# Ten columns of edge rows by single DMAs instead of seven, loads moved to another queue, and other first and last steps

## The chip, the cores and the metric

The kernel runs on one core of a Trainium2 chip. The metric is the device time of one execution in microseconds. Three runs of the kernel before took 738.48, 739.03 and 739.15 us, a median of 739.03.

## The reference

One layer of a graph network over N = 100,000 nodes of 128 floats and E = 25,000 edges (src, dst), sorted by dst:

```python
edge_input = concatenate([x[src], x[dst]], axis=-1)
h = relu(edge_input @ msg_w1 + msg_b1)
message = h @ msg_w2 + msg_b2
messages = segment_sum(message, dst, N)
u = relu(concatenate([x, messages], axis=-1) @ upd_w1 + upd_b1)
out = layernorm(x + u @ upd_w2 + upd_b2)      # over the 128 features, eps 1e-5
```

The node features, the weights and the result are float32.

## The kernel before

Every node is first computed as if it received no message: 49 groups of 2048 nodes, 16 rows to a partition. Beside them go 49 groups of 512 edges, four columns of 128 edges each. For an edge, the rows of x at its source and at its destination are gathered, the message is computed, the messages of equal destinations are summed by a scan along the edges (`same` holds the flag that an edge has the destination of the one before), and the destination's row is computed again with the sum. Where an edge is the last of its destination, that row is scattered over the row that the node pass has stored; the other edges get a row number far outside the output and are skipped.

Step t (0 to 49) handles node group t, edge group t - 1 and the normalisation of what step t - 1 left. The order on each engine is written out by hand in a function `step(t)` for TensorE (L524), ScalarE (L635) and VectorE (L767). TensorE transposes 128x128 blocks into `turned_ps` (L440); ScalarE copies them out (L585) and VectorE computes the low part of a split into two factors (L697, `low_part`); three products make the hidden layer (L445, L446, L448); ScalarE applies the ReLU (L593, L599, L618); TensorE multiplies by `w_out` (L480) on top of a bias product (L467); VectorE adds x (L713) and takes statistics (L718). Normalisation is scale and shift per block of 128 columns, 15 of the 20 blocks on ScalarE (L611, in the four runs of `ACT_RUNS`), five on VectorE (L738). `deviation` (L605) is the square root ahead of it.

DMA is issued from four places.

- GpSimd (L919 on) issues indirect DMAs of 128 rows each: four for the sources of a group (`gather_src`) and four for its destinations (`gather_dst`), into rings of 8 groups (`AHEAD`), and four scatters for a group that is finished (`scatter_group`). A pair of groups is scattered in every second round, 7 groups (`LATE`) behind the gathers; the rest follows after the last gather. A scatter waits until the group is normalised (`dve_normed`) and the node group after it is stored (`z_stored`); the last two groups wait for the last store. The edge rows stand in a ring of 10 groups (`EDGE_RING`). The first two groups (`FIRST`) take their row numbers from lists loaded directly; the others wait for tables that are made by turning the lists on TensorE (`turn_lists`, L506) and converting them on VectorE (`make_tables`, L825).
- SyncE (L278 on) loads x for the nodes (`load_x`, L280), the flags (`load_same`, L287), stores the results (`store`, L298), and brings seven of the source columns row by row: for groups 6, 12, ..., 42 the fourth source column is spread over the six steps before, in parts of 24 or 20 rows. The row numbers of a part are read into registers by one load (`load_numbers`, L310), and then each row is one DMA of 512 B (`rows_by_row`, L316) whose address is made from the register. The last column, of 40 edges, comes this way too.
- ScalarE issues at the start the lists of the first groups (L678), and at the end 20 of the last 40 rows that are scattered one by one (`scatter_last_rows`, L257); SyncE does the other 20. The numbers of these rows are loaded there (L261).

In each round SyncE does: `load_x(t + 3)`, in every second round `load_same(t + 1)`, the rows of this round, a wait until node group t - 2 is normalised, the numbers of the next round, and the store of node group t - 2.

Of the kernel before, what the change touches and what calls it, by code (L numbers as in the profile page):

```python
# [11 lines left out]
I32 = mybir.dt.int32  # L12

# [9 lines left out]
EDGE_RING = 10  # L23
LATE = 7
# [3 lines left out]
FIRST = 2  # L28


BY_ROW_STEPS = (24, 20, 24, 20, 20, 20)
BY_ROW_LAST = 42
# [8 lines left out]
def gnn_resnorm(nc, x, src, dst, msg_w1, msg_b1, msg_w2, msg_b2, upd_w1, upd_b1, upd_w2, upd_b2, out):  # L41
# [17 lines left out]
    assert 0 < REST_ROWS <= 2 * BY_ROW_STEPS[1] and sum(BY_ROW_STEPS) == P  # L59
    BY_ROW = [g for g in range(len(BY_ROW_STEPS), BY_ROW_LAST + 1, len(BY_ROW_STEPS))]  # L60
    assert BY_ROW[-1] <= BY_ROW_LAST and BY_ROW_LAST + 4 < GROUPS - 1
    assert E % SPLIT == 0 and N < FAR

# [33 lines left out]
    with ExitStack() as ctx:  # L97
# [26 lines left out]
        b_split = sb("b_split", [1, 3, QUAD, P], BF16)  # L124
# [19 lines left out]

        out_rows = sb("out_rows", [REST, P], I32)
        same_rows_f = sb("same_rows_f", [REST, P])
# [23 lines left out]
        def early(tile, q, n, dt):  # L170
# [39 lines left out]
        same_rows_made, out_rows_made, sp_scattered, act_scattered = (  # L210
            sem(n) for n in ("same_rows_made", "out_rows_made", "sp_scattered", "act_scattered"))
# [45 lines left out]
        def scatter_last_rows(eng, kind, first, n, done):  # L257

            eng.wait_ge(out_rows_made, 1)
            c, g = COLS - 1, GROUPS - 1  # L260
            _, index = nc.values_load_multi_w_load_instructions(  # L261
                out_rows[c % P:c % P + 1, first:first + n], engines=[kind],
                min_val=0, max_val=N - 1, skip_runtime_bounds_check_because="what lies outside of the output is skipped")
            eng.wait_ge(dve_normed, g + 2)
            eng.wait_ge(z_stored[g % RING], stored(g))
            for p, i in enumerate(index):
                eng.dma_start(out[bass.ds(i, 1), :], edge_z[first + p:first + p + 1, g % EDGE_RING, QUAD - 1, :],
                              bounds_check="skip_entire_dma").then_inc(done, 16)
# [10 lines left out]
        def _(sp):  # L279
# [7 lines left out]
            def load_same(g):  # L287

                q, n = g % RING, min(2, GROUPS - g)
                wait(sp, sum_done, g - RING + 2)  # L290
                row = goes_on[EDGES * g:EDGES * (g + n)].rearrange("(a w) -> a w", a=1).partition_broadcast(P)
                sp.dma_start(same[:, q:q + n, :].rearrange("p g w -> p (g w)"), row).then_inc(same_in[q // 2], 16)

# [16 lines left out]
            def load_numbers(c, what, first, n):  # L310
                _, index = nc.values_load_multi_w_load_instructions(
                    list_rows[c % P:c % P + 1, c // P, what, first:first + n], engines=[mybir.EngineType.SP],
                    min_val=0, max_val=N - 1, skip_runtime_bounds_check_because="it is the number of a row of x")
                return index

            def rows_by_row(to, index, first, done):  # L316
                for p, i in enumerate(index):
                    sp.dma_start(to[first + p:first + p + 1, :], x[bass.ds(i, 1), :]).then_inc(done, 16)

            def numbers_of(t):  # L320

                for k, g in enumerate(BY_ROW):
                    part = t - (g - len(BY_ROW_STEPS))
                    if 0 <= part < len(BY_ROW_STEPS):
                        first = sum(BY_ROW_STEPS[:part])
                        index = load_numbers(QUAD * g + QUAD - 1, SRC, first, BY_ROW_STEPS[part])
                        return src_x[:, g % AHEAD, QUAD - 1, :], index, first, src_by_row[k % 2], g if part == 0 else None, "src"
                part, g = t - BY_ROW_LAST, GROUPS - 1
                if 0 <= part < 4:
                    half = REST_ROWS // 2  # L330
                    to, what, name = (src_x, SRC, "src") if part < 2 else (dst_x, DST, "dst")
                    index = load_numbers(COLS - 1, what, part % 2 * half, REST_ROWS - half if part % 2 else half)
                    return to[:, g % AHEAD, QUAD - 1, :], index, part % 2 * half, rest_by_row, g if part % 2 == 0 else None, name
# [44 lines left out]
            for k in range(3):  # L378
                sp.dma_start(b_parts[k:k + 1, :], b_split[:, k, :, :].rearrange("a q f -> a (q f)")).then_inc(parts_in, 16)
# [710 lines left out]
```

## Time and profile before

| | us |
|---|---|
| plain runs, median | 739.03 |
| profiled execution | 740.22 |
| its span, from the first to the last instruction | 738.6 |
| granted TensorE clock, mean | 0.986 |

The profile is taken from one execution. Its parts used below are the page's busy shares, groups of instructions by line (count, busy time, mean duration, and the idle time before them with what ended it), timelines of one engine (start, duration, idle before), and the durations of one line's instructions. An engine's name with a q (SPq, ACTq) is its sequencer, whose register operations, loads and DMA issues do not count as busy. A number of instructions in one row (x9) is a run of equal ones, with the time from the first's start to the last's end. DMA is busy at 0.5 to 0.7 of its 16 engines in most of the page's slices.

### The profile page before, as it was taken

To read this page: it belongs to the slowest core of one execution; us is meant where nothing else is said; L and a number is where in the kernel's file an instruction comes from. 1 tells how busy PE (TensorE), PEld (TensorE's weight loads), DVE (VectorE), ACT (ScalarE), POOL (GpSimd) and SP (SyncE) were. 2 spreads that over 40 slices of the span, in tenths; PEclk is the share of its full clock that TensorE was granted. 3 is DMA by queue.
4 is the path that set the end of the run, shared out by engine and by line. 5 is a ranking of instruction groups with operands and counts; after the bars stand their busy time and mean duration, and the time that the engine had idled before them with its cause. 6 is when DMAs were issued, how large, how long until landed. Compare 5 with 4: busy or idle time off the path is not lost. (4 is left out here: it accounts for less than half of the span.)

```text
span 738.6 us, 17776 instructions
## 1 busy us (share of the span) xinstructions
PE 697.9 (94%) x4521; PEld 581.6 (79%) x4521; DVE 686.0 (93%) x1507; ACT 652.9 (88%) x1429; POOL 557.0 (75%) x589
## 2 busy tenths in 40 slices
PE   1999999999999999999999999999999999999960
PEld 1788888888888888888888888888888888888840
DVE  4799999999999999999999999999999999999961
ACT  1699999999999999999999999999999999999971
POOL 6777777777777777777777777777777777777776
PEclk9999999999999999999999999999999999999995
DMA  5755675665665665675575666576476566563332
GB/s 157 250 171 178 203 260 183 226 231 192 219 230 185 229 225 179 215 244 180 195 251 194 206 228 205 167 253 222 165 241 221 177 233 234 169 239 115 130 137 99
DMA packets 43069, 148.44 MB, mean 201 GB/s; under 512 B 15275, under 2 KB 18030, under 8 KB 30425
## 3 DMA queue, kind: packets, MB, share of 16 engines
q1 hardware_dynamic: 22323, 110.88, 41.2%
q0 software_dynamic: 18496, 36.40, 18.1%
q8 instruction: 37, 0.61, 0.3%
q14 instruction: 65, 0.53, 0.2%
q10 hardware_dynamic: 2148, 0.02, 0.2%
HBM read 84.71 MB, written 64.25 MB: 202 GB/s over the span
## 5 line engine op out<-in xcount | busy, mean ns | idle before, releaser
L611 ACT ACTIVATE node_z<-node_z,shift,scale 128x128 f32<-128x128 f32 x735 | 303.3, 489 | 0.0
L949 POOL DMA_INDIRECT out<-edge_z,out_t x195 | 190.7, 978 | 60.0 <-issue 58.6
L923 POOL DMA_INDIRECT dst_x<-in_x,dst_t x187 | 177.3, 948 | 57.1 <-issue 54.6
L923 POOL DMA_INDIRECT src_x<-in_x,src_t x180 | 171.7, 954 | 54.9 <-issue 51.9
L480 PEld LDWEIGHTS out_ps<-w_out,node_u 128*128 128x128 f32 x1568 | 206.7, 192 | 6.8 <-ACT node_u L593 0.7
L480 PE MATMUL out_ps<-w_out,node_u 128*128 128x128 f32 x1568 | 206.8, 275 | 0.1
L718 DVE BATCH_NORM_STATS2 stats<-node_z 128x6 f32<-128x256 f32 x392 | 149.8, 424 | 1.8
L697 DVE TENSOR_TENSOR node_xT<-turned_ps,node_xT 128x512 fp32r<-128x512 f32 x196 | 134.5, 686 | 9.1 <-ACT node_xT L585 2.6
L593 ACT ACTIVATE node_u<-pre_ps,b_u 128x512 f32<-128x512 f32 x196 | 133.9, 683 | 4.2 <-PE pre_ps L448 4.0
L713 DVE TENSOR_TENSOR node_z<-out_ps,node_x 128x512 f32<-128x512 f32 x196 | 133.2, 680 | 2.3 <-PE out_ps L480 2.2
L585 ACT ACTIVATE node_xT<-turned_ps 128x512 fp32r<-128x512 f32 x196 | 115.1, 587 | 7.3 <-PE turned_ps L440 7.3
L440 PE MATMUL turned_ps<-ident,node_x 128*128 128x128 f32 x784 | 118.5, 274 | 0.0
L445 PE MATMUL pre_ps<-node_xT,upd_parts 128*128 128x512 f32 x196 | 114.2, 583 | 0.0
L440 PEld LDWEIGHTS turned_ps<-ident,node_x 128*128 128x128 f32 x784 | 97.2, 142 | 16.6 <-issue 0.2
L467 PE MATMUL out_ps<-b_parts,ones 128*128 128x512 bf16 x245 | 93.9, 383 | 0.0
L448 PE MATMUL pre_ps<-node_xT,upd_parts 128*128 128x512 f32 x196 | 82.8, 422 | 0.3 <-DVE node_xT L697 0.2
L446 PE MATMUL pre_ps<-node_xT,upd_parts 128*128 128x512 f32 x196 | 77.3, 394 | 0.0
L757 DVE TENSOR_TENSOR_SCAN summed<-same,summed,edge_ps 128x512 f32<-128x512 bf16 x48 | 60.6, 1262 | 3.3 <-ACT edge_ps L622 3.3
L599 ACT ACTIVATE edge_u<-edge_pre,b_u 128x512 f32<-128x512 f32 x49 | 35.5, 725 | 29.9 <-DVE edge_pre L765 29.3
L738 DVE TENSOR_SCALAR edge_z<-edge_z,scale,shift 128x128 f32<-128x128 f32 x196 | 59.8, 358 | 0.0
L480 PE MATMUL out_ps<-w_out,edge_u 128*128 128x128 f32 x392 | 52.0, 276 | 4.0 <-ACT edge_u L599 4.0
L448 PEld LDWEIGHTS pre_ps<-node_xT,upd_parts 128*128 128x128 f32 x196 | 37.0, 189 | 23.2 <-DVE node_xT L697 16.9
(97 smaller groups left out, 968.6 us busy)
## 6 DMA issues: line engine op xcount, KB each, us to landing
node_x<-in_x SPq DMA_DIRECT2D x49, 1024.0 KB
out<-node_z SPq DMA_DIRECT2D x48, 1024.0 KB
src_x<-in_x SPq DMA_DIRECT2D x936, 0.5 KB
same<-goes_on SPq DMA_DIRECT2D x24, 256.0 KB
out<-edge_z,out_t POOLq DMA_INDIRECT x195
dst_x<-in_x,dst_t POOLq DMA_INDIRECT x187
src_x<-in_x,src_t POOLq DMA_INDIRECT x180
out<-node_z SPq DMA_DIRECT2D x1, 832.0 KB
```

The source lines that it names most:

```text
L440: c = pe.transpose(turned_ps[:, bank, j * P:(j + 1) * P], rows[:, q, first + j, :], ident[:, :])
L445: pe.matmul(to, weight[LOW], xT[:, HIGH, :], start=start, stop=False)
L448: return pe.matmul(to, weight[HIGH], xT[:, LOW, :], start=False, stop=stop)
L480: y = pe.matmul(out_ps[:, bank, j * P:(j + 1) * P], u[:, j * P:(j + 1) * P], w_out[:, :], start=False, stop=(j == QUAD - 1), skip_group_ch ...
L585: act.activation(to, turned_ps[:, place % 2, :], ACT.Copy).then_inc(turn_copied, 1)
L593: act.activation(node_u[:, k % 2, :], pre_ps[:, k % 2, :], ACT.Relu, bias=b_u[:, :]).then_inc(u_done, 1)
L611: scaled = act.activation(z, z, ACT.Identity, bias=shift[:, t % 2, b:b + 1], scale=scale[:, t % 2, b:b + 1])
L697: dve.tensor_tensor(to[:, LOW, :], turned_ps[:, place % 2, :], to[:, HIGH, :], ALU.subtract).then_inc(low_made, 1)
L713: dve.tensor_tensor(z, out_ps[:, place % 2, :].rearrange("p (j f) -> p j f", j=QUAD), rows, ALU.add).then_inc(z_done, 1)
L718: s = dve.bn_stats(stats[:, t % 2, b0 + j:b0 + j + 2, :].rearrange("p b s -> p (b s)"), z[:, j:j + 2, :].rearrange("p b f -> p f b"))
L923: pool.indirect_dma_start(to[:, j, :], None, x[:, :], bass.IndirectOffsetOnAxis(ap=index[:, c + j:c + j + 1], axis=0)).then_inc(done, 16)
L949: pool.indirect_dma_start(out[:, :], bass.IndirectOffsetOnAxis(ap=index[:, j:j + 1], axis=0), rows[:, j, :], None, bounds_check=N - 1, oob ...
```

## The change

- Ten source columns come row by row instead of seven, for groups 5, 9, 14, 18, 23, 27, 32, 36, 41 and 45. Each is cut into nine half steps of 14 or 15 rows, two half steps to a round of SyncE, each with its own load of numbers. The last column's 40 + 40 rows follow as eight half steps of 10.
- The row numbers are multiplied by the 512 bytes of a row once on VectorE (`make_list_at`, and a third operation in `make_out_rows`), and the DMAs address x and out as bytes.
- `load_x(t + 3)` and `load_same` are issued by ScalarE in its step t, between the message bias and the fourth node ReLU; the x of groups 0 to 2 stays on SyncE.
- The edge ring has 14 groups; scatters run nine groups behind, in lumps of four groups.
- First step: three groups have lists of their own; TensorE turns the first two node blocks ahead of the lists; VectorE computes the first low part ahead of the tables; the bias parts are copied once, and repeated four times by the DMA.
- Last step: of the last node group, VectorE normalises five blocks (`ACT_RUNS[2]`), and ScalarE the last four (`ACT_RUNS[3]`) at the end of step 49, ahead of the last edge ReLU. The numbers of the last rows are loaded ahead of their waits.

```diff
--- before.py
+++ after.py
...
@@ -20,16 +21,18 @@
...
 AHEAD = 8
-EDGE_RING = 10
-LATE = 7
+EDGE_RING = 14
+LATE = 9
+
+LUMP = 4
 EPS = 1e-5
...
-FIRST = 2
-
-
-BY_ROW_STEPS = (24, 20, 24, 20, 20, 20)
-BY_ROW_LAST = 42
+FIRST = 3
+
+
+HALVES = (15, 14, 14, 14, 14, 14, 14, 14, 15)
+BY_ROW_COLUMNS = 10
@@ -56,10 +59,13 @@
...
     REST_ROWS = E - P * (COLS - 1)
-    assert 0 < REST_ROWS <= 2 * BY_ROW_STEPS[1] and sum(BY_ROW_STEPS) == P
-    BY_ROW = [g for g in range(len(BY_ROW_STEPS), BY_ROW_LAST + 1, len(BY_ROW_STEPS))]
-    assert BY_ROW[-1] <= BY_ROW_LAST and BY_ROW_LAST + 4 < GROUPS - 1
+    BY_ROW = [(len(HALVES) * (k + 1) - 1) // 2 + 1 for k in range(BY_ROW_COLUMNS)]
+    REST_HALF = len(HALVES) * BY_ROW_COLUMNS
+    assert sum(HALVES) == P and REST_HALF + 8 <= 2 * GROUPS and REST_ROWS % 4 == 0
     assert E % SPLIT == 0 and N < FAR
+    ROW = 4 * D
+
+    x_bytes, out_bytes = (rows.rearrange("n f -> (n f)").bitcast(U8) for rows in (x, out))
...
...
@@ -254,17 +263,22 @@
...
-        def scatter_last_rows(eng, kind, first, n, done):
-
+        def last_numbers(eng, kind, first, n):
             eng.wait_ge(out_rows_made, 1)
-            c, g = COLS - 1, GROUPS - 1
+            c = COLS - 1
             _, index = nc.values_load_multi_w_load_instructions(
                 out_rows[c % P:c % P + 1, first:first + n], engines=[kind],
-                min_val=0, max_val=N - 1, skip_runtime_bounds_check_because="what lies outside of the output is skipped")
+                min_val=0, max_val=ROW * (N - 1), skip_runtime_bounds_check_because="what lies outside of the output is skipped")
+            return index
+
+        def scatter_last_rows(eng, index, first, done):
+
+            g = GROUPS - 1
             eng.wait_ge(dve_normed, g + 2)
...
             for p, i in enumerate(index):
-                eng.dma_start(out[bass.ds(i, 1), :], edge_z[first + p:first + p + 1, g % EDGE_RING, QUAD - 1, :],
+                eng.dma_start(out_bytes[bass.ds(i, ROW)].rearrange("(a f) -> a f", a=1),
+                              edge_z[first + p:first + p + 1, g % EDGE_RING, QUAD - 1, :].bitcast(U8),
                               bounds_check="skip_entire_dma").then_inc(done, 16)
...
...
@@ -309,40 +316,39 @@
...
                 _, index = nc.values_load_multi_w_load_instructions(
-                    list_rows[c % P:c % P + 1, c // P, what, first:first + n], engines=[mybir.EngineType.SP],
-                    min_val=0, max_val=N - 1, skip_runtime_bounds_check_because="it is the number of a row of x")
+                    list_at[c % P:c % P + 1, c // P, what, first:first + n], engines=[mybir.EngineType.SP],
+                    min_val=0, max_val=ROW * (N - 1), skip_runtime_bounds_check_because="a row of x begins there")
                 return index
...
                 for p, i in enumerate(index):
-                    sp.dma_start(to[first + p:first + p + 1, :], x[bass.ds(i, 1), :]).then_inc(done, 16)
+                    sp.dma_start(to[first + p:first + p + 1, :].bitcast(U8),
+                                 x_bytes[bass.ds(i, ROW)].rearrange("(a f) -> a f", a=1)).then_inc(done, 16)
...
-                for k, g in enumerate(BY_ROW):
-                    part = t - (g - len(BY_ROW_STEPS))
-                    if 0 <= part < len(BY_ROW_STEPS):
-                        first = sum(BY_ROW_STEPS[:part])
-                        index = load_numbers(QUAD * g + QUAD - 1, SRC, first, BY_ROW_STEPS[part])
-                        return src_x[:, g % AHEAD, QUAD - 1, :], index, first, src_by_row[k % 2], g if part == 0 else None, "src"
-                part, g = t - BY_ROW_LAST, GROUPS - 1
-                if 0 <= part < 4:
-                    half = REST_ROWS // 2
-                    to, what, name = (src_x, SRC, "src") if part < 2 else (dst_x, DST, "dst")
-                    index = load_numbers(COLS - 1, what, part % 2 * half, REST_ROWS - half if part % 2 else half)
-                    return to[:, g % AHEAD, QUAD - 1, :], index, part % 2 * half, rest_by_row, g if part % 2 == 0 else None, name
-                return None
-
-            def gather_by_row(rows):
-                if rows is None:
-                    return
-                to, index, first, done, new, name = rows
-                if new is not None and new >= AHEAD and name == "src":
-
-                    sp.wait_ge(turned, turn_place[new - AHEAD + 1, "src"] + 1)
-                if new is not None and name == "dst":
-                    sp.wait_ge(z_done, out_place[new - AHEAD + 1, "edge"] + 1)
-                rows_by_row(to, index, first, done)
+                parts = []
+                for h in (2 * t, 2 * t + 1):
+                    k, part = divmod(h, len(HALVES))
+                    if k < BY_ROW_COLUMNS:
+                        g, first, n, what = BY_ROW[k], sum(HALVES[:part]), HALVES[part], SRC
+                    elif REST_HALF <= h < REST_HALF + 8:
+                        k, g, n = None, GROUPS - 1, REST_ROWS // 4
+                        first, what = (h - REST_HALF) % 4 * n, SRC if h < REST_HALF + 4 else DST
+                    else:
+                        continue
+                    parts.append((k, g, what, first, load_numbers(QUAD * g + QUAD - 1 if k is not None else COLS - 1, what, first, n)))
+                return parts
+
+            def gather_by_row(parts):
+                for k, g, what, first, index in parts:
+                    if first == 0 and what == SRC and g >= AHEAD:
+
+                        sp.wait_ge(turned, turn_place[g - AHEAD + 1, "src"] + 1)
+                    if first == 0 and what == DST:
+                        sp.wait_ge(z_done, out_place[g - AHEAD + 1, "edge"] + 1)
+                    to = (src_x if what == SRC else dst_x)[:, g % AHEAD, QUAD - 1, :]
+                    rows_by_row(to, index, first, rest_by_row if k is None else src_by_row[k % 2])
...
...
@@ -387,24 +394,20 @@
...
                 sp.dma_start(last_dst[:, :], dst_pad[1:E_PAD + 1].rearrange("(a g w) -> a g w", a=1, w=EDGES)[:, :, EDGES - 1]).then_inc(last_dst_in, 16)
-            sp.wait_ge(goes_on_out, 16)
-            load_same(0)
             load_x(2)
-            sp.wait_ge(lists_in, 16 * 6)
+            sp.wait_ge(list_at_made, 2)
             rows = numbers_of(0)
             for t in range(STEPS + 2):
-                if has_nodes(t + 3):
-                    load_x(t + 3)
-                if (t + 1) % 2 == 0 and 2 <= t + 1 < GROUPS:
-                    load_same(t + 1)
                 gather_by_row(rows)
+                if t == STEPS + 1:
+                    half = REST_ROWS // 2
+                    last_rows = last_numbers(sp, mybir.EngineType.SP, 0, half)
                 if has_nodes(t - 2):
...
                     store(t - 2)
-            half = REST_ROWS // 2
-            scatter_last_rows(sp, mybir.EngineType.SP, 0, half, sp_scattered)
+            scatter_last_rows(sp, last_rows, 0, sp_scattered)
             for q in range(RING):
...
@@ -523,11 +526,12 @@
...
                 nodes, edges = has_nodes(t), has_edges(t)
-                if nodes:
+
+                if nodes and t:
                     turn(t, 0)
...
                     rows_out(t - 1, 3)
-                if nodes:
+                if nodes and t:
                     turn(t, 1)
...
@@ -563,6 +567,8 @@
...
             pe.wait_ge(ident_made, 2)
+            turn(0, 0)
+            turn(0, 1)
             turn_lists()
...
@@ -584,6 +590,20 @@
...
+            def load_x(t):
+                q = t % RING
+                if t >= RING:
+                    act.wait_ge(z_done, out_place[t - RING, 3] + 1)
+                rows = x[first_node(t):first_node(t) + NODES, :].rearrange("(p j) f -> p j f", j=ROWS)
+                act.dma_start(node_x[:, q], rows).then_inc(x_in[q], 16)
+
+            def load_same(g):
+
+                q, n = g % RING, min(2, GROUPS - g)
+                wait(act, sum_done, g - RING + 2)
+                row = goes_on[EDGES * g:EDGES * (g + n)].rearrange("(a w) -> a w", a=1).partition_broadcast(P)
+                act.dma_start(same[:, q:q + n, :].rearrange("p g w -> p (g w)"), row).then_inc(same_in[q // 2], 16)
+
             def node_relu(t, k):
...
@@ -667,10 +687,20 @@
...
                     message_bias(t)
+                if t == 0:
+                    act.wait_ge(goes_on_out, 16)
+                    load_same(0)
+                if has_nodes(t + 3):
+                    load_x(t + 3)
+                if (t + 1) % 2 == 0 and 2 <= t + 1 < GROUPS:
+                    load_same(t + 1)
                 if nodes:
...
                     normalise(t - 1, ACT_RUNS[1])
+                if t == GROUPS:
+
+                    normalise(GROUPS - 1, ACT_RUNS[3], last=True)
...
@@ -682,10 +712,9 @@
...
             edge_relu(GROUPS)
-            normalise(GROUPS - 1, ACT_RUNS[2])
-            normalise(GROUPS - 1, ACT_RUNS[3], last=True)
             deviation(GROUPS)
-            scatter_last_rows(act, mybir.EngineType.Activation, REST_ROWS // 2, REST_ROWS - REST_ROWS // 2, act_scattered)
+            last_rows = last_numbers(act, mybir.EngineType.Activation, REST_ROWS // 2, REST_ROWS - REST_ROWS // 2)
+            scatter_last_rows(act, last_rows, REST_ROWS // 2, act_scattered)
...
...
@@ -795,6 +825,7 @@
...
                     normalise_first(t - 1)
+                    normalise(t - 1, ACT_RUNS[2])
                     normalise_second(t - 1)
...
@@ -822,10 +853,12 @@
...
-            def make_tables():
+            def cast_lists():
                 dve.wait_ge(lists_in, 16 * 6)
...
                 dve.tensor_copy(list_rows_f[0:REST, 1, :, :], list_rows[0:REST, 1, :, :]).then_inc(lists_f, 1)
+
+            def make_tables():
                 dve.wait_ge(lists_turned, 2)
...
@@ -842,7 +875,14 @@
...
                 dve.wait_ge(same_rows_made, 1)
-                dve.scalar_tensor_tensor(out_rows[:, :], same_rows_f[:, :], float(FAR), last[:, DST, :], ALU.mult, ALU.add).then_inc(out_rows_made, 1)
+                dve.scalar_tensor_tensor(out_rows_f[:, :], same_rows_f[:, :], float(FAR), last[:, DST, :], ALU.mult, ALU.add).then_inc(out_rows_f_made, 1)
+                dve.wait_ge(out_rows_f_made, 1)
+                dve.tensor_scalar(out_rows[:, :], out_rows_f[:, :], float(ROW), None, ALU.mult).then_inc(out_rows_made, 1)
+
+            def make_list_at():
+                dve.wait_ge(lists_f, 2)
+                for k, n in ((0, P), (1, REST)):
+                    dve.tensor_scalar(list_at[0:n, k, :, :], list_rows_f[0:n, k, SRC:DST + 1, :], float(ROW), None, ALU.mult).then_inc(list_at_made, 1)
...
...
@@ -1036,11 +1077,10 @@
...
                 gather_dst(g)
-
-                if g > LATE and (g - LATE) % 2 == 1:
-                    scatter_group(g - LATE - 1)
-                    scatter_group(g - LATE)
-            for g in range((GROUPS - LATE) // 2 * 2, GROUPS):
+                if g > LATE and (g - LATE) % LUMP == LUMP - 1:
+                    for k in range(g - LATE - LUMP + 1, g - LATE + 1):
+                        scatter_group(k)
+            for g in range((GROUPS - LATE) // LUMP * LUMP, GROUPS):
                 scatter_group(g)
...
```

## Rows read from the trace of the kernel before

**Rows 1.** the page, part 1: busy us, share of span, instructions

```profile
PE 697.9 (94%) x4521; PEld 581.6 (79%) x4521; DVE 686.0 (93%) x1507; ACT 652.9 (88%) x1429; POOL 557.0 (75%) x589
```

**Rows 2.** groups by line, GpSimd: busy us, mean ns | idle before, releasers

```profile
L949 POOL DMA_INDIRECT out<-edge_z,out_t x195 | 190.7, 978 | 60.0 <-issue 58.6 <-DMA out<-node_z 1.4
L923 POOL DMA_INDIRECT dst_x<-in_x,dst_t x187 | 177.3, 948 | 57.1 <-issue 54.6 <-DVE node_z L713 1.5 <-DVE edge_z L713 0.6
L923 POOL DMA_INDIRECT src_x<-in_x,src_t x180 | 171.7, 954 | 54.9 <-issue 51.9 <-PE turned_ps L440 3.1
```

**Rows 3.** GpSimd: timeline of the tail, then durations of L949 (min/median/max ns)

```profile
725.86 0.97 POOL L949 DMA_INDIRECT out<-edge_z,out_t  x1 [0.30 <-issue]
727.66 0.97 POOL L949 DMA_INDIRECT out<-edge_z,out_t  x1 [0.83 <-DMA out<-node_z]
...
735.32 0.97 POOL L949 DMA_INDIRECT out<-edge_z,out_t  x1 [0.30 <-issue]
...
L949 POOL DMA_INDIRECT out<-edge_z,out_t x195: 967/972/1074, 93.8 to 735.3; - x195
```

**Rows 4.** timelines of one step in the middle: ScalarE, TensorE, VectorE

```profile
351.12 0.68 ACT L593 ACTIVATE node_u<-pre_ps,b_u 128x512 f32<-128x512 f32 x1
...
352.46 0.59 ACT L585 ACTIVATE node_xT<-turned_ps 128x512 fp32r<-128x512 f32 x1
...
352.19 1.05 PE L480 MATMUL out_ps<-w_out,node_u 128*128 128x128 f32 x8
...
353.51 0.68 DVE L697 TENSOR_TENSOR node_xT<-turned_ps,node_xT 128x512 fp32r<-128x512 f32 x1
...
367.61 0.68 DVE L697 TENSOR_TENSOR node_xT<-turned_ps,node_xT 128x512 fp32r<-128x512 f32 x1
```

**Rows 5.** the last steps: timelines of ScalarE and VectorE, then the sequencers' instructions

```profile
718.52 0.72 ACT L599 ACTIVATE edge_u<-edge_pre,b_u 128x512 f32<-128x512 f32 x1 [1.32 <-DVE edge_pre L765]
719.15 3.55 ACT L611 ACTIVATE node_z<-node_z,shift,scale 128x128 f32<-128x128 f32 x9
722.61 0.28 ACT L605 ACTIVATE std<-stats,eps 128x4 f32<-128x4 f32 x1
727.00 7.82 ACTq L267 DMA_DIRECT2D out<-edge_z  x20
...
716.43 1.28 DVE L757 TENSOR_TENSOR_SCAN summed<-same,summed,edge_ps 128x512 f32<-128x512 bf16 x1 [3.30 <-ACT edge_ps L622]
...
723.34 1.11 DVE L738 TENSOR_SCALAR edge_z<-edge_z,scale,shift 128x128 f32<-128x128 f32 x4
...
L261 ACTq TENSOR_LOAD <-out_rows x1: 1450/1450/1450, 722.1 to 722.1; - x1
...
L308 SPq DMA_DIRECT2D out<-node_z x48: 332/374/381, 77.9 to 722.7; - x48
```

**Rows 6.** the start: timeline of TensorE

```profile
15.12 0.44 PE L510 MATMUL edge_ps<-ident,list_rows_f 128*128 128x128 f32 x1 [8.98 <-DVE list_rows_f L828]
...
17.87 0.79 PE L445 MATMUL pre_ps<-node_xT,upd_parts 128*128 128x512 f32 x1
```

**Rows 7.** SyncE: durations by line (min/median/max ns), then timeline of one step

```profile
L318 SPq FUSED_REGOPS  x976: 37/37/51, 28.3 to 659.8; - x196
L318 SPq MOVE src_x<-in_x x936: 29/29/39, 28.4 to 631.7; - x188
L318 SPq DMA_DIRECT2D src_x<-in_x x936: 224/228/1053, 28.5 to 631.8; - x188
...
L311 SPq TENSOR_LOAD <-list_rows x46: 1380/1456/1797, 26.2 to 645.4; - x46
...
L285 SPq DMA_DIRECT2D node_x<-in_x x49: 333/365/1045, 4.7 to 650.7; - x49
...
L292 SPq DMA_DIRECT2D same<-goes_on x25: 323/456/1959, 25.4 to 676.8; - x25
...
355.37 10.10 SPq L318 DMA_DIRECT2D src_x<-in_x  x24
```

More of the change, by code:

```diff
@@ L12 @@
 I32 = mybir.dt.int32
+U8 = mybir.dt.uint8
 P = 128
@@ L123, in gnn_resnorm @@
         b_row = sb("b_row", [1, 3, P])
-        b_split = sb("b_split", [1, 3, QUAD, P], BF16)
+        b_split = sb("b_split", [1, 3, P], BF16)
         b_parts = sb("b_parts", [P, W], BF16)
@@ L143, in gnn_resnorm @@
         list_rows_f = sb("list_rows_f", [P, 2, 3, P])
+        list_at = sb("list_at", [P, 2, 2, P], I32)
         out_rows = sb("out_rows", [REST, P], I32)
-        same_rows_f = sb("same_rows_f", [REST, P])
+        same_rows_f, out_rows_f = sb("same_rows_f", [REST, P]), sb("out_rows_f", [REST, P])
         node_xT = sb("node_xT", [P, 2, 2, W], F32R)
@@ L209, in gnn_resnorm @@
         src_by_row, rest_by_row = sems("src_by_row", 2), sem("rest_by_row")
-        same_rows_made, out_rows_made, sp_scattered, act_scattered = (
-            sem(n) for n in ("same_rows_made", "out_rows_made", "sp_scattered", "act_scattered"))
+        list_at_made, same_rows_made, out_rows_f_made, out_rows_made, sp_scattered, act_scattered = (
+            sem(n) for n in ("list_at_made", "same_rows_made", "out_rows_f_made", "out_rows_made", "sp_scattered",
+                             "act_scattered"))
         turned, turn_copied = sem("turned"), sem("turn_copied")
@@ L285, in load_x @@
                 sp.dma_start(node_x[:, q], rows).then_inc(x_in[q], 16)
[L287 to L292, printed above, removed]
             def normed(t):
@@ L378, in _ @@
             for k in range(3):
-                sp.dma_start(b_parts[k:k + 1, :], b_split[:, k, :, :].rearrange("a q f -> a (q f)")).then_inc(parts_in, 16)
+                part = b_split[:, k, :].rearrange("a (q f) -> a q f", q=1).to_broadcast([1, QUAD, P])
+                sp.dma_start(b_parts[k:k + 1, :].rearrange("a (q f) -> a q f", q=QUAD), part).then_inc(parts_in, 16)
             sp.dma_start(all_before[:, :], whole(dst_pad[0:E_PAD])).then_inc(before_in, 16)
@@ L768, in step @@
                 nodes, edges = has_nodes(t), has_edges(t)
-                if nodes:
+                if nodes and t:
                     low_part(t, 0)
@@ L900, in _ @@
                     dve.wait_ge(rest_made, k)
-                for j in range(QUAD):
-                    c = dve.tensor_copy(b_split[:, k, j:j + 1, :], part)
-                c.then_inc(split_made, 1)
+                dve.tensor_copy(b_split[:, k:k + 1, :], part).then_inc(split_made, 1)
                 if k < 2:
                     dve.wait_ge(split_made, k + 1)
-                    dve.tensor_tensor(b_row[:, k + 1:k + 2, :], part, b_split[:, k, 0:1, :], ALU.subtract).then_inc(rest_made, 1)
+                    dve.tensor_tensor(b_row[:, k + 1:k + 2, :], part, b_split[:, k:k + 1, :], ALU.subtract).then_inc(rest_made, 1)
             weights_low_part(0, upd1_parts, w_upd1, upd1_in, 16)
+            cast_lists()
+            low_part(0, 0)
             make_tables()
+            make_list_at()
             for t in range(STEPS):
```

## The prediction

> **What bounds the kernel now.** I read the page's busy shares first, then the groups by line for GpSimd, then the end of the timeline, then one step in the middle. The shares [rows 1] name the wrong engine: TensorE shows 94%, VectorE 93%, ScalarE 88%, GpSimd only 75%. But GpSimd's row counts only the 0.95 us of an indirect DMA, and the groups [rows 2] show 0.30 us of "issue" before each: 190.7 + 60.0 us for 195 scatters, 177.3 + 57.1 for 187 destination gathers, 171.7 + 54.9 for 180 source gathers, together 711.7 us. With 16 more for the first two groups at (177.3 + 57.1)/187 = 1.253 us each that is 732 us, in a stretch that starts at 4 us and ends with the last scatter at 735.32 + 0.97 = 736.3 [rows 3]. GpSimd never rests. The one hole in the tail is before 727.66, where it waited 0.83 instead of 0.30 us for the store of the last nodes; the next six follow at (735.32 - 727.66)/6 = 1.277 us. From its last scatter to the end of the span are 738.6 - 736.3 = 2.3 us of landing and drain.
>
> Compute is a second limit, nearly as late. A step repeats at 367.61 - 353.51 = 14.10 us on VectorE [rows 4], which has hardly a hole; GpSimd's share of a step is 8 x 1.253 + 4 x 1.277 - 1.253/6 = 14.9 us, so it sets the end, and only 10 us of tail separate the two: VectorE ends at 723.34 + 1.11 = 724.45 [rows 5]. What ties them is that the last two groups' scatters wait for the last store (issued 722.7, landed about 726.9).
>
> **The change, part by part.**
>
> *Three more columns by row.* Seven columns become ten, so 578 indirect DMAs become 575. Each is one source gather of 1.26 us ((171.7 + 54.9)/180), and GpSimd has no slack to swallow it: -3.8 us.
>
> *The tail.* ScalarE stood 1.32 us before the last edge ReLU at 718.52, and only behind it ran nine blocks for 3.55 us, at whose end the last store could start [rows 5]. Now VectorE takes five of the nine, inside its own hole of 3.30 us before 716.43 (at 1.11/4 us a block: 1.4 us), and ScalarE runs the other four ahead of that ReLU: from 717.20 for 4/9 x 3.55 = 1.6 us, to 718.8. The store starts 3.9 us earlier and lands about 723.0. The ReLU starts 0.3 us later, but the nine blocks no longer stand before the deviation at 722.61, so VectorE still ends near 724.3. GpSimd reaches group 47 at 725.86 + 1.27 - 3.8 = 723.3: its hole of 0.53 us closes. -0.5 us. The last 40 rows, now from SP and ScalarE at 727.00 for 7.8 us, start near 724.4 and take less each; they end by 732, before GpSimd, and earn nothing. Group 48 needs VectorE's end (724.3) at 728.4: no wait.
>
> *Start.* TensorE waited 8.98 us for the lists at 15.12, and its first product came at 17.87 [rows 6]. Now the two first turns stand ahead of the lists, VectorE makes nine casts fewer, and the first low part stands ahead of five table operations. I take 2.5 us of earlier compute, between 0 and 17.87 - 15.12 plus a little, 3.5. It moves no indirect DMA of GpSimd, whose first 16 run from lists of their own (24 now, for three groups of edges instead of two). So it earns nothing at the end; it is a reserve: the last store would land near 720.5, 2.8 us before GpSimd asks for it.
>
> *SP.* A row costs it a fused register operation (37 ns), a move (29) and the DMA (228) [rows 7], and with gaps 10.10/24 = 0.42 us. Ten columns in nine half steps are 1280/45 = 28.4 rows a step instead of 20 to 24, and two loads of numbers instead of one, 1.46 us each. At 0.42: 28.4 x 0.42 + 2.92 + 0.37 (store) = 15.2 us, more than the 14.10 of a step. But a byte address leaves nothing to multiply, VectorE does it once for all. I take it that the fused operation and its gap go (37 ns and a third of the 126 ns of gaps): 0.34 us. Then 9.7 + 2.9 + 0.4 = 13.0 us, 1.1 below the step. SP also loses the loads of x and flags and the wait for them. The break-even is (14.10 - 3.29)/28.4 = 0.38 us a row. In this term I chose, since no row shows a byte-addressed DMA; the ends are 0.27 and 0.42.
>
> *x and flags on ScalarE's queue.* 0.365 us (x), every step, and 0.456 us (flags), every second [rows 7], before the fourth node ReLU. Does ScalarE pay? The tail shows its sequencer running ahead: the load of out_rows begins at 722.1, though it stands behind the deviation that the engine starts only at 722.61, while blocks are still running to 722.70 [rows 5]. So the issue of x lies beside the message bias and costs nothing; with the flags behind it (0.82 us) some tenths may stick out. Cover: the ReLU at 351.12 ends 351.80 and TensorE uses it at 352.19 (0.39 us); the next copy ends at 353.05 and VectorE takes it at 353.51 (0.46 us) [rows 4]. I take 0 to 0.1 us in 24 steps, below 2.5 us in all, and the reserve of the start takes it. Ends: nothing, and the whole 0.82 us.
>
> *Lumps of four, scatters nine groups behind, a ring of 14.* The number of scatters stays. Gathers run further ahead (51 scatters instead of 35 behind the last gather, by the code), so TensorE is less likely to wait. The buffer that a gather writes was left eight groups before, some 30 us before GpSimd gets there. A few hundredths fewer per change of kind: 0 to -0.5 us; I take 0.
>
> A row in the profile speaks of the shared port: one scatter took 1074 ns where the median is 972 [rows 3], at 723.2, when VectorE ran four scale-and-shift blocks of 128x128 [rows 5]. The change adds five such blocks and two conversions of the lists: 0.1 us each at most, 0.3 in all, which I add. The Trainium skill ("SBUF — State Buffer", section "Who interferes with whom") says that a two-port VectorE operation locks GpSimd out of writing descriptors for the whole instruction. By that rule each of the seven would cost up to its own length, some 2 us in all if every one met a descriptor write; the row shows 0.1 us for four, and the sum goes by the row.
>
> **Sum.** -3.8 - 0.5 + 0.3 = -4.0 us; span 738.6 -> 734.6. The profiled execution took 740.22 us, 1.2 more than the median of 739.03 of the three plain runs; I subtract from the median: 735.0 us.
>
> **Rivals.**
> A. SP becomes the bound. If the byte address saves nothing (0.42 us a row), SP falls 1.1 us behind in each of 45 steps, 50 us; columns are finished some 1.8 steps, 25 us, before their use, so from step 25 or so TensorE waits for rows, and the end comes 25 us later: about 760 us. Decides at 0.38 us a row. For it: the DMA alone is 228 of 294 ns and stays. Against: the fused operation has only the address to make.
> B. ScalarE pays for its issues. If nothing is hidden, 0.82 us in 24 steps less 0.39 of cover, 24 x 0.43 = 10.3 us of compute, less the 2.8 us reserve: 7.5 us on 735.0, 742.5 us. For it: it has only 12% of idle time [rows 1], and VectorE, which waits for its copies, none. Against: the load at 722.1.
> C. The tail does not move: the store of the last nodes still lands near 726.9 because something else holds it (SP's queue, the compute start not earlier and steps 0.1 us longer). Then GpSimd's 3.8 us turn into a wait at group 47: 738.5 us, no change.
> D. The indirect DMAs get cheaper too (less switching, fewer other DMAs before them): 0.5 to 1 us more, 734.
>
> **How the numbers follow.** Forecast 0.66, D 0.07, B in part (736 to 737.5) 0.07, B in full 0.05, C 0.07, A 0.08. The likeliest, 735.0, has a range of its own of 734.2 to 736. The range for 8 in 10 reaches from 733.6 to 738.3. What can be told from no change is 0.2%, 1.5 us: faster is the forecast, D and partial B, 0.80; same is C, 0.07; slower is A and full B, 0.13.
>
> **What would show it.** 575 indirect DMAs, still without holes, at 1.25 and 1.28 us; no hole before group 47; the last store issued near 716 to 719; rows on SP at 0.34 us with no fused operation; the step at 14.1 us; first product near 15.4. Wrong would be: a wait of TensorE for src_x, a store that is issued later with each step, a wait of GpSimd for a store, or a step longer than 14.15 us.

## The result and the profile after

The changed kernel takes 862.91 us, median of 6 runs (861.97 to 865.42), against 738.95 us of the kernel before beside it: a ratio of 1.1685, 95% interval 1.1673 to 1.1696. The prediction was 735.0 us and faster. It is wrong by 128 us and in sign.

The waits of the profile after name it (engine, line, releaser: us in total, times, longest us):

```profile
POOL out L990 <- issue: 179.3, 190, 12.2
ACT edge_h L638 <- PE edge_ps L451: 120.6, 49, 5.9
DVE node_z L742 <- DMA out<-node_z: 105.9, 42, 5.3
PEld edge_ps L451 <- DVE src_xT L726: 92.5, 41, 4.9
```

The first line holds the 0.3 us before every scatter too. VectorE waits in 42 steps, 2.5 us on average, for a DMA out<-node_z: the first sum with x of a node group may not overwrite a slot of the ring of four before the result in it is stored. Before, no such wait is among the large ones. TensorE and ScalarE then wait for VectorE. GpSimd's idle time before its scatters grew from the 60 us of [rows 2] to 187 us; in the middle it stood 8.97 us before the four scatters of one group. By the code these also wait for a store, though the profile calls the wait "issue":

```profile
352.97 0.97 POOL L990 DMA_INDIRECT out<-edge_z,out_t  x1 [8.97 <-issue]
...
351.75 0.69 DVE L742 TENSOR_TENSOR node_z<-out_ps,node_x 128x512 f32<-128x512 f32 x1 [3.34 <-DMA out<-node_z]
```

Stores come from SyncE, so its queue is the next view. One round of it, and the durations by line (ns, min/median/max), the counterparts of [rows 7]:

```profile
347.86 0.37 SPq L315 DMA_DIRECT2D out<-node_z  x1
348.33 10.51 SPq L325 DMA_DIRECT2D src_x<-in_x  x28
365.31 0.38 SPq L315 DMA_DIRECT2D out<-node_z  x1
...
L325 SPq MOVE src_x<-in_x x1320: 29/29/39, 26.5 to 808.7; - x189
L325 SPq DMA_DIRECT2D src_x<-in_x x1320: 227/228/1430, 26.6 to 808.7; - x189
...
L318 SPq TENSOR_LOAD <-list_at x98: 1140/3054/3593, 21.8 to 822.3; - x98
```

A round lasts 365.31 - 347.86 = 17.45 us, against a step of 14.10. The 28 rows end at 358.84, at 10.51/28 = 0.375 us each, and there is no fused operation any more: that part came nearly as expected. Behind them, up to the next store, stand 6.47 us with two loads of row numbers. A load of 14 or 15 numbers takes 3.05 us; before, one of 20 or 24 took 1.46. With 48 rounds of 17.4 us SyncE has no time to wait for anybody: in its own list of waits the store's wait for ScalarE is 9.4 us, two times, where it was 48.6 us before. The steps of the whole kernel follow it. (The mean granted TensorE clock was 0.950, against 0.986 before. TensorE has no part in SyncE's round, so I take this as following from the waits; no run tests it by itself.)

### The profile page after: what moved, and what is told of

Read it like the earlier page. It is cut to its first block and busy times, and to the rows that moved or that the text cites. A ratio compares the mean times of both kernels' runs of the same rounds, so it can differ in the third digit from the quotient of the medians.

```text
span 861.0 us, 17493 instructions
## 1 busy us (share of the span) xinstructions
PE 745.3 (87%) x4440; PEld 601.9 (70%) x4521; DVE 690.0 (80%) x1506; ACT 659.2 (77%) x1424; POOL 552.6 (64%) x586
## 5 line engine op out<-in xcount | busy, mean ns | idle before, releaser
L483 PEld LDWEIGHTS out_ps<-w_out,node_u 128*128 128x128 f32 x1568 | 218.6, 202 | 9.6 <-ACT node_u L613 1.0
L483 PE MATMUL out_ps<-w_out,node_u 128*128 128x128 f32 x1568 | 217.0, 284 | 5.3 <-issue 1.5
L964 POOL DMA_INDIRECT dst_x<-in_x,dst_t x183 | 173.1, 946 | 55.8 <-issue 54.3
L964 POOL DMA_INDIRECT src_x<-in_x,src_t x173 | 164.4, 950 | 52.7 <-issue 50.9
L443 PE MATMUL turned_ps<-ident,node_x 128*128 128x128 f32 x784 | 126.8, 288 | 4.6 <-DMA node_x<-in_x 4.6
L638 ACT ACTIVATE edge_h<-edge_ps,b_h 128x512 f32<-128x512 f32 x49 | 33.7, 688 | 120.6 <-PE edge_ps L451 120.6
L443 PEld LDWEIGHTS turned_ps<-ident,node_x 128*128 128x128 f32 x784 | 103.5, 149 | 22.0 <-issue 7.9
L451 PE MATMUL edge_ps<-src_xT,msg_parts 128*128 128x512 f32 x49 | 25.3, 516 | 74.8 <-DVE src_xT L726 74.6
L451 PEld LDWEIGHTS edge_ps<-src_xT,msg_parts 128*128 128x128 f32 x49 | 9.6, 196 | 93.0 <-DVE src_xT L726 92.5
L470 PE MATMUL out_ps<-b_parts,ones 128*128 128x512 bf16 x164 | 66.0, 403 | 0.0
```

The costliest lines, as they stand in the source:

```text
L443: c = pe.transpose(turned_ps[:, bank, j * P:(j + 1) * P], rows[:, q, first + j, :], ident[:, :])
L451: return pe.matmul(to, weight[HIGH], xT[:, LOW, :], start=False, stop=stop)
L483: y = pe.matmul(out_ps[:, bank, j * P:(j + 1) * P], u[:, j * P:(j + 1) * P], w_out[:, :], start=False, stop=(j == QUAD - 1), skip_group_ch ...
L964: pool.indirect_dma_start(to[:, j, :], None, x[:, :], bass.IndirectOffsetOnAxis(ap=index[:, c + j:c + j + 1], axis=0)).then_inc(done, 16)
```

## Experiments

**Why are the loads slow?** In the kernel before the parts of a column begin at 0, 24, 44, 68, 88 and 108, all multiples of four. After, they begin at 0, 15, 29, 43, ..., 113, and none but the first is one. The last column's parts of ten give both kinds: the loads that begin at 0 and 20 take 1.14 to 1.29 us, those that begin at 10 and 30 take 2.1 to 2.2. Here are two of them, one of each kind:

```profile
L318 SPq TENSOR_LOAD <-list_at x2: 1151/1680/2208, 797.6 to 798.8; - x2
```

Theory A: the start decides. Rivals: two loads in a row or the new queue beside them (B), or the odd count (C).

First, all parts cut so that they begin at multiples of four:

```diff
-HALVES = (15, 14, 14, 14, 14, 14, 14, 14, 15)
+HALVES = (16, 16, 12, 16, 12, 16, 12, 16, 12)
...
-                        k, g, n = None, GROUPS - 1, REST_ROWS // 4
...
+                        k, g = None, GROUPS - 1
+                        first, n = ((0, 12), (12, 8), (20, 12), (32, 8))[(h - REST_HALF) % 4]
...
```

> The kernel after, with each part of a column cut so that its row numbers begin at a multiple of four in the list: HALVES = (16, 16, 12, 16, 12, 16, 12, 16, 12), and the last column's parts of 12, 8, 12 and 8 rows. Rows, DMAs and the count of loads stay. Theory A (a load of numbers is slow, 3.1 us instead of 1.5, where it begins off a multiple of four numbers, 16 bytes): each load takes 1.2 to 1.5 us, SP's round 13 us, a step 14.1 us as before, and the sum of the prediction holds: 733 to 737 us. Theory B (the loads are slow because there are two in a row, or because ScalarE's queue now moves x beside them): loads stay at 3.1 us and the time at 860.

742.92 us (740.58 to 745.15), ratio 1.0053 (1.0035 to 1.0070). 120 of the 124 us are gone, by another cut of the same rows. Then nearly the same counts, but 8 bytes off:

```diff
-HALVES = (15, 14, 14, 14, 14, 14, 14, 14, 15)
+HALVES = (14, 16, 12, 16, 12, 16, 12, 16, 14)
```

> The kernel after with HALVES = (14, 16, 12, 16, 12, 16, 12, 16, 14): the counts are nearly those of the aligned version, but all parts but the first begin 2 numbers (8 bytes) behind a multiple of four. Theory A, in the form that 16 bytes matter: loads of 12 to 16 numbers at 2.5 to 3.3 us, time 845 to 870. In the form that 8 bytes are enough: 1.5 us and 735. If only odd counts were slow (theory C): 1.5 us and 735 too.

864.48 us, in one run. Against the aligned version, the second load of a round takes 2.56 instead of 0.77 us for 12 numbers and 3.39 instead of 1.01 for 16 (medians). Eight bytes of alignment don't help. Then the change's own parts, with a load that begins at the multiple of four below:

```diff
+                more = first % 4
...
-                    list_at[c % P:c % P + 1, c // P, what, first:first + n]
+                    list_at[c % P:c % P + 1, c // P, what, first - more:first + n]
...
-                return index
+                return index[more:]
```

> The kernel after with its own parts of 15 and 14 rows; each load begins at the multiple of four below the part's first number and the registers in front are not used, so it reads 14 to 18 numbers, mostly odd or uneven counts. Theory A: loads at 1.3 to 1.6 us, time 733 to 738. Theory C (the count decides, not the start): loads stay near 3 us, time near 860.

741.41 us (737.91 to 746.05), ratio 1.0037 (1.0010 to 1.0063). Each load reads up to three numbers more and takes half the time. This separates the start from the count: C is out as the cause of the 3 us. The count still matters a little. In this run, among the loads that stand second in their round, the median for 15 numbers is 1.41 us, for 17 it is 1.25 and for 16 only 1.01. One of 15 and one of 16:

```profile
L319 SPq TENSOR_LOAD <-list_at x1: 1382/1382/1382, 119.8 to 119.8; - x1
L319 SPq TENSOR_LOAD <-list_at x1: 1012/1012/1012, 134.1 to 134.1; - x1
```

Last, the kernel before, its one load a round moved off by one number:

```diff
-BY_ROW_STEPS = (24, 20, 24, 20, 20, 20)
+BY_ROW_STEPS = (25, 20, 24, 20, 20, 19)
```

> The kernel before with BY_ROW_STEPS = (25, 20, 24, 20, 20, 19): one load a round, one queue, parts that begin 1 number behind a multiple of four. Theory A: 0.2 us a number, so the loads of parts that begin off take 3.9 to 5 us instead of 1.5, SP's round becomes 8.6 + 4.4 + 1.2 = 14.2 us and more with its waits, and the time is 740 to 775. Theory B: loads at 1.5 us and 739.

803.74 us, in one run: two numbers in a constant make the kernel before 65 us slower, with one load a round and nothing new on ScalarE's queue. B is out as well. My upper end of 775 was too low, by the rows: in its long rounds 24 rows take 10.51 us (0.44 each) where I had added 8.6, while the load behind them takes 4.35, near the 4.4 that I had. The loads in the four kernels, in this order (x98 or x46; ns min/median/max):

```profile
L318 SPq TENSOR_LOAD <-list_at x98: 529/988/1292, 21.8 to 692.7; - x98
```

```profile
L318 SPq TENSOR_LOAD <-list_at x98: 1138/2937/3987, 23.0 to 825.3; - x98
```

```profile
L319 SPq TENSOR_LOAD <-list_at x98: 761/1406/1775, 21.5 to 693.9; - x98
```

```profile
L311 SPq TENSOR_LOAD <-list_rows x46: 1380/4333/5403, 26.7 to 717.7; - x46
```

Off a multiple of four a number costs about 0.2 us (4.33 us for 20, 3.05 for 14 or 15, 2.2 for 10), on it about 0.06 to 0.13 (0.99 for 12 or 16, 1.41 for 15 to 17, 1.46 for 20 or 24, 1.14 to 1.29 for 10). What in the load makes this so, no run shows. And one load does not fit: SyncE's load of the first 20 of the last rows' numbers (`out_rows`) begins at 0 and takes 3.0 to 3.3 us in every kernel here, the one before included, while ScalarE's load of the 20 behind them takes 1.4 to 1.6. In the aligned version:

```profile
L269 SPq TENSOR_LOAD <-out_rows x1: 3101/3101/3101, 725.4 to 725.4; - x1
L269 ACTq TENSOR_LOAD <-out_rows x1: 1475/1475/1475, 728.5 to 728.5; - x1
```

So for the lists a start off a multiple of four is shown to be the cause, but it is not the only thing that can make a load this slow; the other stays open. It happens once, at the end.

**Where are the 8 us between 743 and the 735 predicted?** The aligned version's timeline of ScalarE, in a step with flags:

```profile
350.93 0.33 ACTq L599 DMA_DIRECT2D node_x<-in_x  x1
351.12 0.64 ACT L643 ACTIVATE edge_ps<-edge_ps,b_fold 128x512 f32<-128x512 f32 x1
351.30 1.21 ACTq L606 DMA_DIRECT2D same<-goes_on  x1
352.61 0.69 ACT L614 ACTIVATE node_u<-pre_ps,b_u 128x512 f32<-128x512 f32 x1 [0.85 <-issue]
...
724.94 0.71 ACT L620 ACTIVATE edge_u<-edge_pre,b_u 128x512 f32<-128x512 f32 x1
```

The issue of x lies beside the message bias, as predicted. The flags' issue right behind it takes 1.21 us instead of 0.4, and the ReLU stands 0.85 us for it. The list of the node ReLUs' waits for issue comes to 10.9 us, 15 times:

```profile
ACT node_u L614 <- issue: 10.9, 15, 1.0
```

The last edge ReLU comes at 724.94 instead of the 718.52 of [rows 5]: the reserve of the start is spent and 6 us more. So GpSimd now waits for the store ahead of the scatters of group 46:

```profile
723.96 0.97 POOL L991 DMA_INDIRECT out<-edge_z,out_t  x1 [7.79 <-issue]
```

Three runs on that, all on the aligned version: the flags on SyncE behind its rows, both loads on SyncE, and the flags on ScalarE's queue in another place (behind the five blocks in the middle of the step).

```diff
+                if (t + 1) % 2 == 0 and 2 <= t + 1 < GROUPS:     # SyncE, behind gather_by_row(rows)
+                    load_same(t + 1)
...
```

> The aligned version with the flags issued by SyncE again (behind its rows of the round), x still by ScalarE. Theory D (the aligned version lost 6 us of compute up to step 49 because the flags' issue stands right behind that of x on ScalarE's queue, takes up to 1.3 us there and holds the fourth node ReLU back by 0.85 us in every second step): the ReLU's wait for issue goes, steps 14.1 us, the last store near 719, GpSimd without the hole of 7.8 us before 723.96; 734 to 736 us. Theory E (the compute time was lost elsewhere, to x on that queue or to more traffic beside it): 740 to 743.

736.32 us (734.64 to 739.02), ratio 0.9971 (0.9956 to 0.9986).

```diff
+                if has_nodes(t + 3):     # SyncE, ahead of gather_by_row(rows)
+                    load_x(t + 3)
...
```

> The aligned version with x and flags both on SyncE as before. SyncE's round becomes 28.4 rows at 0.36 us, two loads at 1.0, x 0.4, flags 0.25, store 0.4 and the wait of x for VectorE: 13.5 to 15 us against a step of 14.1. Theory D: ScalarE free of issues, so 734 to 737 if SyncE keeps pace; if the wait for VectorE inside the round makes it late, stores come later with each step and the time is 738 to 760.

738.48 us (736.24 to 740.45), ratio 0.9993 (0.9983 to 1.0004): within 0.2% of the kernel before. x on SyncE, ahead of the rows, costs about 2 us again, though the two intervals just touch; the profile shows GpSimd with a hole of 4.48 us before the scatters of group 46.

```diff
                     normalise(t - 2, ACT_RUNS[2])
+                if t % 2 == 1 and t + 1 < GROUPS:     # ScalarE
+                    load_same(t + 1)
...
```

> The aligned version with the flags still on ScalarE's queue, but issued behind the five blocks in the middle of its step, where 2 us of blocks are queued in front of the next wait. Theory D: the issue is 0.4 us again, as x is ten us away, and lies beside the blocks; 734 to 736 us. If ScalarE's sequencer is not far enough ahead there, up to 0.4 us in every second step come back: 738.

736.13 us (734.40 to 737.45), ratio 0.9953 (0.9935 to 0.9972). Theory D holds for both: it is the place behind x that costs 7 us, not the queue. The flags' issue in its new place takes 0.33 us, 4.9 us behind that of x:

```profile
364.71 0.34 ACTq L599 DMA_DIRECT2D node_x<-in_x  x1
...
369.60 0.33 ACTq L606 DMA_DIRECT2D same<-goes_on  x1
```

The version with the flags on SyncE ends like this (timeline of GpSimd, then ScalarE and the waits of ScalarE for issue):

```profile
717.76 0.97 POOL L990 DMA_INDIRECT out<-edge_z,out_t  x1 [1.80 <-issue]
...
722.86 1.03 POOL L990 DMA_INDIRECT out<-edge_z,out_t  x1 [0.30 <-issue]
...
730.59 0.97 POOL L990 DMA_INDIRECT out<-edge_z,out_t  x1 [0.30 <-issue]
...
716.97 0.71 ACT L624 ACTIVATE edge_u<-edge_pre,b_u 128x512 f32<-128x512 f32 x1
...
ACT edge_u L624 <- issue: 0.6, 1, 0.6
```

The last indirect DMA ends at 731.56, where [rows 3] had 736.3; its span is 734.2 us, where the prediction had 734.6. The last store is issued at 717.1, inside the 716 to 719 of the prediction.

**Are the terms of the sum right?** On that version (736.32 us) one part at a time was undone.

```diff
-BY_ROW_COLUMNS = 10
+BY_ROW_COLUMNS = 7
...
-    REST_HALF = len(HALVES) * BY_ROW_COLUMNS
+    REST_HALF = len(HALVES) * 10
```

> The version with aligned parts and the flags on SyncE, but with seven columns by row instead of ten (groups 5 to 32), so 578 indirect DMAs. If GpSimd's serial work is what the end hangs on, 3 x 1.26 = 3.8 us are added to it, less the 1.8 us that it waited for the store of the node group before: 2 us more than with ten columns, about 738. If the end hangs on the compute alone, no change, 736.

737.28 us (736.93 to 737.69), ratio 0.9982 (0.9973 to 0.9991). The medians lie 1.0 us apart, which is not clear of noise (0.9971 and 0.9982, and the intervals overlap), but it is well short of 3.8. The traces point to the reason: with seven columns GpSimd has no hole before group 46, and with ten it stands there for 1.80 us, so part of its gain goes into a wait for the compute.

```diff
-                if t == GROUPS:
-                    normalise(GROUPS - 1, ACT_RUNS[3], last=True)
...
             edge_relu(GROUPS)
+            normalise(GROUPS - 1, ACT_RUNS[2])
+            normalise(GROUPS - 1, ACT_RUNS[3], last=True)
...
```

> The same version with the last step as before: ScalarE normalises nine blocks of the last node group behind the last edge ReLU, VectorE none of them. By the prediction the last store is issued 3.6 us later and GpSimd waits that long before the last seven scatters, less what slack it had there: 737 to 740 against 736.

738.92 us (738.12 to 739.96), ratio 1.0006 (0.9997 to 1.0015): 2.6 us for the last step, clear of noise. With that step as before, the ten columns and the rest gain nothing over the kernel before, which is what rival C said would happen if the tail did not move. The hole is where it was predicted, before group 47:

```profile
725.60 0.99 POOL L988 DMA_INDIRECT out<-edge_z,out_t  x1 [3.63 <-issue]
```

The lists ahead of the first node blocks, and the tables ahead of the first low part:

```diff
+            turn_lists()
             turn(0, 0)
             turn(0, 1)
-            turn_lists()
```

> The same version with the lists turned ahead of the first node blocks and the tables made ahead of the first low part. Compute begins 1 to 2 us later. By the prediction this is a reserve and moves the end by less than that; as the version has no reserve left (GpSimd waits 1.8 us for the store of the node group 47), I expect the whole of it now: 737 to 738.

737.33 us (736.63 to 738.15), ratio 0.9980 (0.9971 to 0.9989): 1.0 us by the medians, again not clear of noise. In the profiles its first product comes at 18.43 instead of 16.49, and GpSimd's hole before group 46 is 4.22 us instead of 1.80, so the later start does reach the end. The rows addressed by number again:

```diff
...
-                    sp.dma_start(to[first + p:first + p + 1, :].bitcast(U8),
-                                 x_bytes[bass.ds(i, ROW)].rearrange("(a f) -> a f", a=1)).then_inc(done, 16)
+                    sp.dma_start(to[first + p:first + p + 1, :], x[bass.ds(i, 1), :]).then_inc(done, 16)
```

> The same version with the rows addressed by their number again (a fused register operation a row, SyncE), still ten columns in nine half steps and two loads a round. A row costs 0.40 to 0.42 us instead of 0.36, a round of SyncE 11.7 + 2.0 + 0.6 = 14.3 us against a step of 14.1: it begins to be late at the last columns, 736 to 745. If the fused operation were hidden under the DMA's issue, 736 and 0.36 us a row.

809.81 us (806.98 to 810.85), ratio 1.0954 (1.0938 to 1.0970). The direction was foreseen, the size not. Two rounds of it, 0.45 and 0.47 us a row:

```profile
341.25 0.37 SPq L322 DMA_DIRECT2D out<-node_z  x1
341.81 12.65 SPq L332 DMA_DIRECT2D src_x<-in_x  x28
356.63 0.38 SPq L322 DMA_DIRECT2D out<-node_z  x1
357.20 13.03 SPq L332 DMA_DIRECT2D src_x<-in_x  x28
```

and one of the version with bytes, 0.35 us a row, the shortest of four:

```profile
352.11 0.37 SPq L322 DMA_DIRECT2D out<-node_z  x1
352.58 9.83 SPq L332 DMA_DIRECT2D src_x<-in_x  x28
364.52 0.37 SPq L322 DMA_DIRECT2D out<-node_z  x1
```

Over the four rounds of 28 rows that begin between 338 and 389 us, 28 rows take 12.7 us with the fused operation (12.41 to 13.03) and 10.5 without it (9.83 to 11.17): 0.45 against 0.37 us a row, so the operation of 37 ns costs about 0.08. The round with it is 15.2 to 16.1 us, longer than a step of 14.1, and the time follows. With bytes SyncE has room and waits for the normalisation. Without the byte address ten columns make this kernel 10% slower: this is the part of the change that the rest rests on.

**One try at more.** ScalarE's last four blocks of node group 47 ahead of the deviation, for an earlier store:

```diff
                     normalise(t - 2, ACT_RUNS[2])
+                if t == GROUPS:
+                    normalise(t - 2, ACT_RUNS[3], last=True)
...
-                if has_nodes(t - 2):
+                if has_nodes(t - 2) and t < GROUPS:
                     normalise(t - 2, ACT_RUNS[3], last=True)
```

> The version with aligned parts and the flags on SyncE, and in step 49 ScalarE runs the last four blocks of node group 47 right behind the five before them, ahead of the deviation and of the source copy. The store of node group 47 starts 2 to 2.7 us earlier, so GpSimd's wait of 1.8 us before the scatters of edge group 46 goes; the source copy starts 0.7 us later, and with it the end of the compute and the last store. If the end hangs on GpSimd: 1 us less than the 736.3 of the version without it. If it hangs on the last store: up to 0.7 us more.

737.48 us (735.12 to 738.29), ratio 0.9978 (0.9968 to 0.9987). The hole before group 46 is gone, but one of 1.48 us stands before group 47, for VectorE's blocks of edge_z. Nothing is gained. The best versions of this study are the two with the flags away from x, 736.1 and 736.3 us, 0.3 to 0.5% below the kernel before.

## Why the prediction was wrong

- *Loads of numbers on SyncE: wrong, and this is the step that failed.* "two loads of numbers instead of one, 1.46 us each" took the price from [rows 7], where all parts begin at multiples of four, and carried it to parts that mostly do not. 3.05 us was measured: 3.2 us more in a round than I had. It makes the round 17.4 us, and it is 120 of the 124 us, shown by the aligned version. The load was in the list of what the change does twice as often; I bounded the row, at 0.27 and 0.42, and not the load.
- *Rival A had the mechanism and another trigger.* SyncE became the bound, but through its loads, not its rows. The first thing to be late was not a column, as rival A had it, but the store, which stands last in the round: VectorE waited for it in 42 steps, TensorE not for src_x. With 0.08 and 760 us it was neither likely nor dear enough. Its break-even of 0.38 us a row lies between the two that ran: 0.45 gives 810 us, 0.37 gives 736.
- *Row at 0.34 us: somewhat low.* Rounds of 28 rows show 0.35 to 0.41, one operation fewer; the operation was worth about 0.08, as I had it (0.42 - 0.34).
- *ScalarE's issues: half right.* The issue of x is hidden, that of the flags behind it is not. For the steps with flags I took 0 to 0.1 us, from the flags' median of 0.456; measured are 1.21 us of issue and 0.85 of wait in the step shown, 10.9 us of wait in 15 steps, and 7 us in the time. Rival B, with 742.5 us, had the better size (the aligned version takes 742.9), but by another way: it had both issues unhidden, and only the flags' is.
- *Three columns fewer on GpSimd: the term itself right (575 indirect DMAs, 1.25 and 1.28 us), its worth not.* Undoing it costs 1.0 us, within noise, and not 3.8. GpSimd alone no longer sets the end once the tail is cut; the compute is as late.
- *The tail: right in place, 2.6 us.* I counted only the hole of 0.5 us as a gain and 3.8 for the columns. In fact the columns earn nothing without the tail. The sum, 735.0, comes within 1.3 us of the version without the two flaws, but that is luck: its terms did not measure as they stood in it.
- *The shared port: little to see.* In the version that ends at 734.2 us the scatter beside VectorE's last four blocks took 1.03 us (at 722.86, the others 0.97), 0.06 us more. The Trainium skill ("SBUF — State Buffer", section "Who interferes with whom") says that of a VectorE instruction in a two-port mode and GpSimd the one that issues first holds the shared ports for the whole instruction and the other is blocked. A block here is 1.11/4 = 0.28 us, and the trace shows no delay of that length. The 0.3 us that I added for this can't be told from the rest.
- *The start: mis-sized.* The first product comes at 16.0 in the aligned version, 1.9 us earlier, not 2.5. I had called it a reserve that earns nothing at the end; undoing it cost 1.0 us by the medians, within noise, and a hole of GpSimd longer by 2.4 us.

## What to carry to other kernels

A price read from a row holds for the shape that the row has: where a change gives an operation another start, count or place in its queue, that operation needs a bound of its own, most of all when the change doubles how often it runs. Add up a queue's round against the step before and after, and look at what stands last in it, since that is what becomes late. Two large DMAs issued back to back on one queue can hold up the engine behind the second; with 4.9 us between them both were free here.

## What the runs showed of the hardware

- A load of numbers from the lists into SyncE's registers takes about 0.2 us a number where it begins off a multiple of four 4-byte numbers, and 0.06 to 0.13 us on one: 4.33 against 1.46 us at 20 to 24 numbers. An offset of 8 bytes is as slow as one of 4 or 12 (864.5 and 862.9 us). On a multiple of four, 16 numbers take less than 15 (medians of 1.01 and 1.41 us in like places).
- A fused register operation of 37 ns ahead of a DMA lengthened a series of 28 DMAs by about 0.08 us each (12.7 against 10.5 us), twice its own duration.
- The issue of a DMA from ScalarE's queue lies beside its activations (0.33 us from 350.93, under a block and the bias that starts at 351.12), and no wait of the engine is seen for it. The issue of a second large DMA right behind it took 1.21 us and held the next activation for 0.85.
